# Decoder block on one core: zero products ahead of the first tokens, query and key weights halved by results, token means on TensorE, outer orders anew

### What does this kernel compute?

```python
n = _layernorm(x)                                  # 8 x 100 x 512
Q, K, V = proj(wq, bq), proj(wk, bk), proj(wv, bv) # 16 heads of 32
Q, K = rope(Q), rope(K)
pd = sigmoid(n.mean(axis=1) @ wd.T + bd)           # the token means
log_decay = log(1 - exp2(-5 - 8 * pd))
attn = softmax(Q @ K.T / sqrt(32) + clip(j - i, 0) * log_decay)
x = x + (silu(n @ wg.T + bg) * groupnorm(attn @ V)) @ wo.T + bo
x = x + cross_attention(_layernorm(x), ctx_1024)
n = _layernorm(x)
losses = mean((relu(n @ W_enc + b_enc) @ W_dec + b_dec - n) ** 2)   # per sequence, 8 experts
adp = connected_idx[argmin(losses)]
x = x + n @ W_base + b_base + relu(n @ W_down[adp] + b_down[adp]) @ W_up[adp] + b_up[adp]
```

### What was edited?

- TensorE runs 16 products with a tile of zeros (128 x 512) before the first step, and 4 more behind each of gn1, gn2 and gn3. Their results are not used. GpSimd sets the zeros and a column of ones first.
- Halves of wq and wk hold all 512 inputs and 256 results, and are laid out so in memory. Product Q with results j waits for half j alone.
- At each gn TensorE also multiplies each chunk of the tokens by the column of ones; VectorE copies the 32 columns of sums once, at gt7, in place of one reduction for each sequence.
- The loads of x for the self-attention stage count on three semaphores, one for each buffer, in place of one.
- FIRST and LAST are new orders for all five engines; the periods between are as before.

```diff
 FIRST = {
     "PE": """
-        gn0.0 gn1.0 gn2.0 gn3.0 gn4.0 Q0.0 gn5.0 gn6.0 Q1.0 Q2.0 gn7.0 V0.0 Q3.0 dp0.0 V1.0 G0.0 Q4.0 k0.0 G1.0 k1.0 Q5.0
+        gn0.0 gn1.0 gn2.0 gn3.0 Q0.0 gn4.0 Q1.0 gn5.0 gn6.0 Q2.0 gn7.0 Q3.0 V0.0 dp0.0 V1.0 Q4.0 G0.0 G1.0 k0.0 k1.0 G2.0
...
     "DVE": """
-        gs0.0 gv0.0 gs1.0 gt0.0 gv1.0 gs2.0 gw0.0 gv2.0 gt1.0 dec0.0 gt2.0 gw1.0 gt3.0 gs3.0 gt4.0 gv3.0 gw2.0 R0.0 gw3.0
-        gt5.0 gw4.0 gt6.0 gw5.0 R1.0 gt7.0 gw6.0 Vs0.0 gw7.0 R2.0 gw8.0 dp0.0 R3.0 gw9.0 Vs1.0 R4.0 dec2.0 pad0.0 dec3.0
...
+        gs0.0 gv0.0 gw0.0 gs1.0 gt0.0 gv1.0 gt1.0 gs2.0 dec0.0 gt2.0 gt3.0 gv2.0 gw1.0 gs3.0 gw2.0 gv3.0 gt4.0 R0.0 gw3.0
+        gt5.0 R1.0 gw4.0 gt6.0 gw5.0 gt7.0 R2.0 dp0.0 gw6.0 gw7.0 Vs0.0 dec2.0 R3.0 Vs1.0 gw8.0 dec3.0 gw9.0 dec4.0 pad0.0
...
     "SP": """
-        gx0.0 gc0.0 gx1.0 gl0.0 gx2.0 c0.0 smean.0 gl1.0 gl2.0 gx3.0 c1.0 gr0.0 c2.0 gl3.0 gl4.0 gl5.0 c3.0 c4.0 gl6.0
...
+        gx0.0 gl0.0 gx1.0 gc0.0 gx2.0 smean.0 gx3.0 gl1.0 gl2.0 c0.0 gr0.0 gl3.0 c1.0 smean.1 c2.0 gl4.0 gl5.0 c3.0 c4.0
...
 LAST = {
     "PE": """
-        smean.7 M0.6 v0.7 M1.6 svar.7 k0.7 M2.6 k1.7 M3.6 M4.6 W0.6 S0.6 S1.6 M5.6 k2.7 M6.6 sturn.7 S2.6 M7.6 O0.6
...
+        smean.7 k0.7 M0.6 v0.7 svar.7 M1.6 M2.6 k1.7 M3.6 M4.6 W0.6 M5.6 S0.6 S1.6 k2.7 M6.6 sturn.7 S2.6 O0.6 M7.6
...
+        zeros = view(xWo0, 0, (P, E), F16)
...
+        ones1 = sb("ones1", [T, 1], F32)
...
         def half(i):

             name, cut = ALLW[i // 2], slice(2 * (i % 2), 2 * (i % 2) + 2)
-            return d["w"][name][:, cut], wsplit[name][:, :, cut]
+            if name in ("wq", "wk"):
+
+                to = wsplit[name][:, :, :, 2 * P * (i % 2):2 * P * (i % 2 + 1)]
+                return d["w"][name][:, i % 2], astage[:, i % NSTA].rearrange("p a (b e) -> p (a b) e", b=2), to
+            return d["w"][name][:, cut], astage[:, i % NSTA], wsplit[name][:, :, cut]
...
-                sp.dma_start(x1[:, n % 3], d["x"][n]).then_inc(s_self[4], 16)
+                sp.dma_start(x1[:, n % 3], d["x"][n]).then_inc(s_xin[n % 3], 16)
...
+            pool.memset(zeros[:, :], 0.0).then_inc(a_zero, 1)
+            pool.memset(ones1[:, :], 1.0).then_inc(a_ones, 1)
...
                     dve.wait_ge(a_nhi, arg + 1)
-                    dve.tensor_reduce(nmean[:, :, arg], src, AX.X, ALU.add)
+                    if arg == B - 1:
+
+                        sums_at = ps[:, bank_of("dp", 0, 0), 0:C * B].rearrange("p (c b) -> p c b", b=B)
+                        dve.tensor_copy(nmean[:, :, :], sums_at)
...
+            def keep_busy(n):
+
+                for _ in range(n):
+                    pe.matmul(ps[:, 5, :], zeros[:, 0:P], zeros[:, :], start=True, stop=True)
+
+            pe.wait_ge(a_zero, 1)
+            keep_busy(16)
             pe.wait_ge(a_ident, 16)
+            pe.wait_ge(a_ones, 1)
...
                     for c in range(C):
-                        mm = pe.transpose(ps[:, bank, c * T:(c + 1) * T], antok[:, arg % 2, c * P:(c + 1) * P], ident[0:T, 0:T])
+                        pe.transpose(ps[:, bank, c * T:(c + 1) * T], antok[:, arg % 2, c * P:(c + 1) * P], ident[0:T, 0:T])
+                        at = c * B + arg
+                        mm = pe.matmul(ps[:, bank_of("dp", 0, 0), at:at + 1], antok[:, arg % 2, c * P:(c + 1) * P], ones1[:, 0:1],
+                                       start=True, stop=True)
                     mm.then_inc(a_tp, 1)
+                    if arg in (1, 2, 3):
+                        keep_busy(4)
                 elif task == "Q":
                     w, j, hf = QK[arg]
                     name = ("wq", "wk")[w]
                     after(pe, a_mul, arg - 1)
-                    pe.wait_ge(a_wlo, weights_in(name))
+                    pe.wait_ge(a_wlo, weights_in(name) - 1 + j)
```

More of the change, by code:

```diff
@@ new lines @@
+        dp1.0 Q5.0 sscore0.0 sscore1.0 G3.0 sscore2.0 V2.0 sscore3.0 Q6.0 k2.0 strans0.0 Q7.0 strans1.0 strans2.0 V3.0
+        sout0.0 V4.0 sscore0.1 sout1.0 strans3.0 G4.0 sout2.0 sout3.0 sscore1.1 sscore2.1 k3.0 sscore3.1 G5.0 smean.0 V5.0
+        v0.0 svar.0 k4.0 strans0.1 G6.0 V6.0 strans1.1 sturn.0 k5.0 sproj.0 sout0.1 sout1.1 strans2.1 v1.0 strans3.1
+        nturn.0 k6.0 nproj.0 sout2.1 sout3.1 k7.0 v2.0 v3.0 M0.0 smean.1 sscore0.2 sscore1.2 M1.0 k0.1 M2.0 v4.0 svar.1
+        M3.0 v5.0 M4.0 W0.0 v0.1 S0.0 sscore2.2 M5.0 k1.1 M6.0 S1.0 v1.1 M7.0 k2.1 M8.0 O0.0 sturn.1 k3.1 S2.0 M9.0
@@ L120 @@
+        sproj.1 W1.0 S3.0 O1.0 k4.1 S4.0 S5.0 M10.0 O2.0 O3.0 k5.1 M11.0 nturn.1 O4.0 strans0.2 S6.0 sscore3.2 M12.0 W2.0
+        S7.0 strans1.2 O5.0 M13.0 S8.0 O6.0 nproj.1 sout0.2 O7.0 S9.0 M14.0 v2.1 M15.0 S10.0 O8.0 O9.0 strans2.2 W3.0
+        S11.0 O10.0 S12.0 k6.1 O11.0 S13.0 sout1.2 v3.1 S14.0 O12.0 k7.1 strans3.2 sout2.2 v4.1 S15.0 sout3.2 O13.0 v5.1
+        O14.0 O15.0
     """.split(),
     "ACT": """
-        gs0.0 c0.0 gn0.0 c1.0 gn1.0 gt0.0 gs1.0 gt1.0 gw0.0 gn2.0 gs2.0 c2.0 gn3.0 gt2.0 gw1.0 gt3.0 gn4.0 gw2.0 gn5.0
@@ L123 @@
[L123 to L131, removed]
+        gs0.0 gw0.0 gn0.0 gn1.0 gt0.0 c0.0 gs1.0 gt1.0 c1.0 gn2.0 gn3.0 gt2.0 gs2.0 gt3.0 gw1.0 gn4.0 gw2.0 c2.0 gn5.0
@@ new lines @@
+        gs3.0 gt4.0 gn6.0 c3.0 gw3.0 gn7.0 gt5.0 c4.0 gt6.0 gw4.0 H0.0 gw5.0 c5.0 c6.0 gt7.0 gw6.0 H1.0 gw7.0 Vs0.0 H2.0
+        c7.0 dec2.0 gw8.0 c0.1 Vs1.0 gw9.0 H3.0 dec3.0 dec4.0 Gs0.0 k0.0 gw10.0 gw11.0 c1.1 k1.0 Gs1.0 Gs2.0 H4.0 gw12.0
+        c2.1 Gs3.0 gw13.0 Vs2.0 H5.0 sexp0.0 sexp1.0 c3.1 sexp2.0 k2.0 strans0.0 strans1.0 strans2.0 Vs3.0 sexp3.0
+        strans3.0 gw14.0 Vs4.0 c4.1 Gs4.0 sexp0.1 c5.1 sexp1.1 k3.0 H6.0 sdev.0 Gs5.0 Vs5.0 c6.1 v0.0 svar.0 k4.0 sexp2.1
+        strans0.1 H7.0 gw15.0 sexp3.1 sturn.0 Gs6.0 strans1.1 k5.0 Vs6.0 strans2.1 sln.0 gw16.0 nturn.0 c7.1 v1.0
@@ L132 @@
+        strans3.1 k6.0 nproj.0 k7.0 gw17.0 v2.0 v3.0 sdev.1 v4.0 k0.1 v5.0 c0.2 svar.1 W0.0 c1.2 v0.1 S0.0 k1.1 sexp0.2
+        S1.0 v1.1 k2.1 sturn.1 sexp1.2 k3.1 S2.0 sexp2.2 S3.0 W1.0 k4.1 sln.1 S4.0 S5.0 k5.1 nturn.1 strans0.2 S6.0 W2.0
+        c2.2 S7.0 strans1.2 S8.0 c3.2 nproj.1 S9.0 c4.2 v2.1 S10.0 strans2.2 W3.0 S11.0 S12.0 k6.1 c5.2 S13.0 sexp3.2 v3.1
+        S14.0 c6.2 k7.1 strans3.2 S15.0 v4.1 c7.2 v5.1
     """.split(),
     "DVE": """
-        gs0.0 gv0.0 gs1.0 gt0.0 gv1.0 gs2.0 gw0.0 gv2.0 gt1.0 dec0.0 gt2.0 gw1.0 gt3.0 gs3.0 gt4.0 gv3.0 gw2.0 R0.0 gw3.0
@@ L145 @@
-        sout3.2 v4.1 ssum.2 v5.1
+        gs0.0 gv0.0 gw0.0 gs1.0 gt0.0 gv1.0 gt1.0 gs2.0 dec0.0 gt2.0 gt3.0 gv2.0 gw1.0 gs3.0 gw2.0 gv3.0 gt4.0 R0.0 gw3.0
+        gt5.0 R1.0 gw4.0 gt6.0 gw5.0 gt7.0 R2.0 dp0.0 gw6.0 gw7.0 Vs0.0 dec2.0 R3.0 Vs1.0 gw8.0 dec3.0 gw9.0 dec4.0 pad0.0
+        Gs0.0 k0.0 R4.0 k1.0 dp1.0 gw10.0 Gs1.0 gw11.0 sscore0.0 Gs2.0 sscore1.0 smax0.0 R5.0 Vs2.0 sscore2.0 smax1.0
+        sscore3.0 smax2.0 R6.0 Gs3.0 smax3.0 strans0.0 k2.0 R7.0 strans1.0 Vs3.0 gw12.0 strans2.0 strans3.0 sscore0.1
@@ new lines @@
+        sout0.0 sout1.0 sout2.0 smax0.1 sout3.0 Vs4.0 Gs4.0 sscore1.1 smax1.1 ssum.0 sscore2.1 smean.0 k3.0 gw13.0 sdev.0
+        smax2.1 sscore3.1 Gs5.0 svar.0 Vs5.0 snew.0 k4.0 gw14.0 smax3.1 strans0.1 v0.0 sgate.0 sturn.0 gw15.0 Gs6.0
+        strans1.1 k5.0 sproj.0 sout0.1 snt.0 sout1.1 strans2.1 Vs6.0 nturn.0 strans3.1 v1.0 k6.0 gw16.0 nproj.0 sout2.1
+        sout3.1 k7.0 gw17.0 pad1.0 v2.0 ssum.1 M0.0 v3.0 M1.0 sscore0.2 smean.1 M2.0 sdev.1 svar.1 M3.0 X0.0 sscore1.2
+        k0.1 smax0.2 v4.0 v5.0 M4.0 smax1.2 v0.1 M5.0 sscore2.2 snew.1 M6.0 k1.1 M7.0 sgate.1 M8.0 k2.1 v1.1 sturn.1
@@ L146 @@
+        smax2.2 X1.0 k3.1 sproj.1 M9.0 k4.1 M10.0 O3.0 snt.1 M11.0 k5.1 nturn.1 X2.0 strans0.2 M12.0 sscore3.2 M13.0
+        strans1.2 O7.0 M14.0 nproj.1 sout0.2 M15.0 X3.0 v2.1 strans2.2 O11.0 smax3.2 sout1.2 k6.1 v3.1 strans3.2 sout2.2
+        k7.1 sout3.2 v4.1 ssum.2 v5.1 O15.0
     """.split(),
     "POOL": """
-        c0.0 c1.0 c2.0 c3.0 c4.0 c5.0 H0.0 c6.0 H1.0 c7.0 H2.0 c0.1 H3.0 sbias0.0 c1.1 H4.0 sbias1.0 sbias2.0 sbias3.0
-        c2.1 H5.0 sbias0.1 c3.1 sbias1.1 sbias2.1 sbv.0 c4.1 c5.1 sbias3.1 snew.0 sbias0.2 H6.0 c6.1 late0.0 sbias1.2 H7.0
@@ L150 @@
-        late1.0 sbias2.2 c7.1 sbv.1 c0.2 c1.2 snt.0 S0.0 S1.0 snew.1 S2.0 sbias3.2 c2.2 S3.0 S4.0 S5.0 S6.0 S7.0 c3.2 S8.0
-        S9.0 S10.0 S11.0 c4.2 S12.0 S13.0 c5.2 c6.2 S14.0 S15.0 snt.1 sbv.2 c7.2
+        c0.0 c1.0 c2.0 c3.0 c4.0 H0.0 c5.0 c6.0 H1.0 c7.0 H2.0 H3.0 c0.1 sbias0.0 sbias1.0 sbias2.0 sbias3.0 H4.0 c1.1
+        H5.0 c2.1 c3.1 sbias0.1 c4.1 sbias1.1 sbv.0 sbias2.1 sbias3.1 sbias0.2 c5.1 H6.0 c6.1 sbias1.2 snew.0 late0.0 H7.0
+        late1.0 sbv.1 c7.1 snt.0 c0.2 sbias2.2 S0.0 snew.1 c1.2 S1.0 S2.0 sbias3.2 S3.0 S4.0 S5.0 S6.0 c2.2 S7.0 S8.0 c3.2
@@ L152 @@
+        S9.0 S10.0 c4.2 S11.0 S12.0 c5.2 snt.1 S13.0 S14.0 c6.2 sbv.2 S15.0 c7.2
     """.split(),
     "SP": """
-        gx0.0 gc0.0 gx1.0 gl0.0 gx2.0 c0.0 smean.0 gl1.0 gl2.0 gx3.0 c1.0 gr0.0 c2.0 gl3.0 gl4.0 gl5.0 c3.0 c4.0 gl6.0
```

(47 more changed lines are left out.)

54 lines of the change are left out of this document (29 added, 25 removed).

### What does the profiler show before the change?

The page is one execution under the profiler, slowest core; times in us unless marked ns, Lnnn a source line. Parts: engine busy times, 40 slices in busy tenths (PEclk is TensorE's granted clock), DMA queues, the critical chain, the costliest instruction groups (busy, mean ns, idle before and its releaser), DMA issues.

```text
span 714.3 us, 17718 instructions
## 1 busy us (share of the span) xinstructions
PE 660.7 (92%) x6421; PEld 413.7 (58%) x6421; DVE 540.3 (76%) x1033; ACT 486.6 (68%) x1236; POOL 441.4 (62%) x488
## 2 busy tenths in 40 slices
...
GB/s 222 201 218 194 173 134 200 133 149 13 116 144 73 74 120 116 14 105 157 36 89 136 86 43 121 124 1 96 152 88 72 75 99 32 89 1 1 61 30 123
DMA packets 82291, 73.43 MB, mean 103 GB/s; under 512 B 45405, under 2 KB 71261, under 8 KB 82206
## 3 DMA queue, kind: packets, MB, share of 16 engines
...
## 4 chain that ended last, share of the span: by engine, by line
PE 60%; DVE 21%; POOL 7%; issue 6%; DMA 3%; ACT 2%; SPq 1%; DVEq 0%; POOLq 0%; ACTq 0%
PE b_ps L67 44%; DVE b_mx L1146 5%; PE b_ps L1470 4%; PE b_ps L1486 3%; PE b_ps L1498 3%; POOL b_late L725 2%; DMA b_self<-in_xt 2%; DVE b_late L1052 1%; DVE b_keys L1133 1%; PE b_ps L1546 1%; DVE k_xWq L1069 1%; PE b_ps L1500 1%; POOL k_ch L781 1%; POOL b_keys L770 1%; PE b_ps L1523 1%
## 5 line engine op out<-in xcount | busy, mean ns | idle before, releaser
L725 POOL TENSOR_TENSOR b_late<-b_late 128x300 f16<-128x300 f32 x256 | 199.7, 804 | 97.0 <-ACT b_late L899 96.5
L1146 DVE TENSOR_REDUCE b_mx<-b_ps 100x1 f32<-100x722 f32 x128 | 115.4, 902 | 27.4 <-PE b_ps L1470 26.3
L67 PE MATMUL b_ps<-k_xWkv,k_ch 128*128 128x512 f16 (+1 forms) x576 | 132.0, 379 | 0.0
L67 PE MATMUL b_ps<-k_ch,k_xWkv 128*128 128x361 f16 x768 | 129.9, 319 | 1.1 <-DVE k_xWkv L1052 1.0
L896 ACT ACTIVATE b_late<-b_ps 128x300 f32<-128x300 f32 x256 | 109.9, 429 | 23.8 <-PE b_ps L1486 22.8
L899 ACT ACTIVATE b_late<-b_ps 128x300 f16<-128x300 f32 x256 | 112.2, 438 | 1.9 <-PE b_ps L1498 1.2
L720 POOL TENSOR_TENSOR k_ch<-b_cst,k_ch 128x361 f16<-128x361 f32 x64 | 59.5, 930 | 81.7 <-ACT k_ch L862 81.7
L67 PEld LDWEIGHTS b_ps<-k_ch,k_xWkv 128*128 128x128 f16 x768 | 73.4, 98 | 42.9 <-DVE b_keys L1133 1.5
L67 PEld LDWEIGHTS b_ps<-k_xWkv,k_ch 128*128 128x128 f16 (+1 forms) x576 | 56.2, 101 | 56.9 <-issue 0.4
L67 PE MATMUL b_ps<-b_late 128*128 128x400 f16 (+2 forms) x360 | 73.8, 361 | 1.5 <-DVE b_late L1047 1.3
L1470 PE MATMUL b_ps<-b_late 96*128 96x361 f16 x256 | 61.9, 323 | 11.6 <-DVE b_mx L1146 10.0
...
## 6 DMA issues: line engine op xcount, KB each, us to landing
b_late<-b_keys SPq DMA_DIRECT2D x192, 90.2 KB, 2.2
...
b_late<-b_q SPq DMA_DIRECT2D x96, 25.0 KB, 1.9
...
```

Source lines behind the costliest of these rows:

```text
L67: mm = pe.matmul(out, stationary(a, c), moving(b, c), start=(start and i == 0), stop=(stop and i == len(steps) - 1))
L725: pool.tensor_tensor(pl[:, arg % 2, half, 0:T], p32[:, (2 * H * n + 2 * arg + t) % 3], ph[:, arg % 2, half, 0:T], ALU.subtract).then_inc(s ...
L1146: dve.tensor_reduce(mx[:, arg:arg + 1], ps[0:T, MX:MX + 2, 0:SH], AX.XY, ALU.max).then_inc(mx_done, 1)
```

### What were the times without the change?

| | |
|---|---|
| median of 3 runs | 715.68 us (712.3 to 716.83) |
| profiled execution | 716.1 us |
| its span in the trace | 714.3 us |
| TensorE products (PE) | 660.7 us busy, 92% of the span |
| VectorE (DVE) | 540.3 us, 76% |
| ScalarE (ACT) | 486.6 us, 68% |
| GpSimd (POOL) | 441.4 us, 62% |
| chain that ended last | PE 60%, DVE 21%, POOL 7%, issue 6%, DMA 3%, ACT 2% |

### What was predicted before the run?

The prediction took VectorE as the limit until 57.67 us, then TensorE. Gains of 3.9 + 1.5 + 1 = 6.4 us, with added TensorE work counted as nothing, took 715.7 to 709.3 us; range 703 to 715.5 us.

### What happened to the run time?

Run time went up by 0.63%.

The changed kernel took 719.45 us (median of 11 runs, 716.79 to 724.22) against 715.19 us for the kernel before (11 runs, 712.30 to 716.84). The ratio is 1.0063, with a 95% interval of 1.0038 to 1.0088: slower, by about 4.5 us. The profiled execution has a span of 717.1 us against 714.3.

A forecast was written before the change was run, and what follows sets the result against it.

The forecast's parts named there:

- until 57.67 us TensorE waits for others: First stage, up to 57.67 us: TensorE waits, the chain being almost wholly VectorE's from about 14.7 us; afterwards TensorE is the limit.
- The term of 3.9 us for the reductions: First stage, behind the token load: seven of eight token sums of 562 ns leave VectorE, one small copy replaces them; 3.9 us gained.
- 32 weight loads: TensorE, first stage: added loads of 188 ns, at most 6 us, in a stretch where it waits anyway; counted as nothing.
- The terms for the first query product: First stage, TensorE: start 3 to 5 us sooner than 24.08 us, zeros winning up to 2.2 us; 1.5 us counted for both.
- The term of 1 us for the new orders: Both ends of the kernel: new outer orders shift steps there; 1 us gained, give or take 4.
- The strongest way to the other side: New last order leaves TensorE waiting for VectorE or ScalarE; zeros and extra loads delay first transposes, eating the lead: 719 us.
- if the later stages keep that lead: Stages after the first: if they keep the lead from TensorE becoming the limit sooner, the end moves by as much.

### Why was the prediction wrong?

**The main cause of the measured outcome.** The token sums moved from VectorE to TensorE, which from its first query product on was as fully used and paid more for them. With the sums put back on VectorE and all else as changed, the kernel took 715.33 us in place of 719.45, a ratio of 0.9984 (0.9958 to 1.0010) to the kernel before against 1.0063 (1.0038 to 1.0088). And with nothing but this part put into the kernel before, it became slower: 716.84 us, ratio 1.0022 (1.0008 to 1.0036). By itself the part thus costs only about 0.2%; in the changed kernel, where its removal gives back the whole loss, it works together with the zeros and the new order of transfers, as told below.

**The step that failed: "until 57.67 us TensorE waits for others".** The prediction took VectorE for the limit of the first 57 us, because VectorE was busy 9.97 of 10 us at 40 to 50 us and the chain of waits ran through it, and it counted all added work on TensorE as nothing. From 24 us on TensorE had no room either. One window of the kernel before, from the first query product to the last product ahead of k0, the first context key product, and then its part from 30 us on (us; then busy us and count of TensorE products, of weight loads, VectorE, ScalarE, GpSimd; granted clock, DMA share, GB/s):

```profile
24.00:57.00 33.00, 32.30 (x177) 17.06 (x177) 30.43 (x46) 18.24 (x30) 11.73 (x9) 1.00 0.66 210
...
30.00:57.00 27.00, 26.38 (x156) 14.18 (x153) 26.47 (x35) 16.37 (x25) 10.04 (x7) 1.00 0.66 205
```

TensorE is busy 32.30 of 33.00 us. Some 2 us of that are slowness and not work: its first query product, up to 30.2 us, took 6.27 us where the same 24 products took 4.23 us later. From 30 us on the two engines are equally full, TensorE 26.38 and VectorE 26.47 of 27 us. The timeline of TensorE in the kernel before (start us, us, what), here from 46.53 us on, has the products back to back, so that this busy time is not an artefact of modelled ends:

```profile
46.53 0.36 PE L1435 MATMUL b_ps<-b_gate 128*16 128x8 f32 x8
46.82 2.76 PE L67 MATMUL b_ps<-b_late 128*128 128x512 f16 x12
49.52 0.39 PE L1428 MATMUL b_ps<-b_wrow,b_two_ones 33*128 33x512 f16 x1
49.83 6.83 PE L67 MATMUL b_ps<-b_late 128*128 128x512 f16 x36
57.67 2.02 PE L67 MATMUL b_ps<-k_ch,k_xWkv 128*128 128x361 f16 x12 [1.01 <-DVE k_xWkv L1052]
```

The longest wait in it is 1.01 us, and the only other one 0.28 us. These, and an earlier start of the first query product, were all that a lighter VectorE could give in this stretch. The window that the prediction itself rested on had the sign: TensorE 10.00 of 10.00 us at 40 to 50 us.

**The term of 3.9 us for the reductions** (seven of the eight token sums, taken off VectorE) was right as work and wrong as time. The eight reductions of 562 ns did leave VectorE. What the same sums cost on TensorE was mis-sized as well: 32 weight loads, "at most 6 us", counted as nothing. The trace of the changed kernel has 64 products by ones, two for each, with 64 weight loads, 10.7 us of TensorE's time. From one transpose with its products by ones to the next there are 0.285 us, as the first lines of a step at the full clock show (timeline of TensorE, changed kernel):

```profile
28.35 0.25 PE L1430 MATMUL b_ps<-ident,b_self 100*128 100x100 f32 x1
28.44 0.30 PE L1432 MATMUL b_ps<-b_ones,b_self 100*128 100x1 f32 x2
28.61 0.28 PE L1430 MATMUL b_ps<-ident,b_self 100*128 100x100 f32 x1
28.73 0.30 PE L1432 MATMUL b_ps<-b_ones,b_self 100*128 100x1 f32 x2
28.89 0.28 PE L1430 MATMUL b_ps<-ident,b_self 100*128 100x100 f32 x1
...
29.46 4.22 PE L67 MATMUL b_ps<-b_late 128*128 128x400 f16 x24
```

A step of four transposes takes 1.11 us (28.35 to 29.46). In the kernel before eight transposes, two steps, fit between two query products in 0.69 us:

```profile
30.19 0.85 PE L1408 MATMUL b_ps<-ident,b_self 100*128 100x100 f32 x8
30.88 0.33 PE L67 MATMUL b_ps<-b_late 128*128 128x400 f16 x1
```

So each step became longer by 0.76 us (1.11 less half of 0.69). Four of the steps stand behind the first query product in the new order: 3.0 us on an engine without a gap. The width of a product does not set this price: by these lines one token chunk's pair of one-column products adds about 0.2 us, more than two transposes of 100 columns (0.09 us each). That the weight loads set it was not tried by a run. The Trainium skill ("TensorE: Matmul & The Clock Gate", section "LDWEIGHTS (loading the stationary operand)") has a load's time go by the columns of the stationary operand; the trace agrees in so far as the one column comes with two loads of 128 columns, whose records have a mean of 242 ns.

With the sums back on VectorE the same stretch shows both prices. The step behind the first query product began at 24.01 us in place of 28.35, and the turns of tokens were short again; against that TensorE waited 2.69 us for VectorE ahead of the first value product, which then took 4.19 us, where the same 12 products took 2.75 us in the kernel without zeros and ones. k0 came at 57.79 us in place of 60.66. So VectorE was a limit as well, as predicted, but not the only one.

**The terms for the first query product** (sooner by 3 to 5 us, shorter by up to 2.2 us by the zeros, of which 1.5 us were counted) came out small: it started at 22.8 us in place of 24.1 and took 5.55 us in place of 6.29. In front of it stood 1.73 us of zeros between the third and the fourth turn of tokens and 1.73 us behind the fourth, and those turns ran at half the clock with their products by ones, 2.1 us each. With the zeros and no products by ones both gains came in full: it started at 19.95 us and took 4.22 us, but TensorE then waited 2.69 us for VectorE ahead of the first value product. With zeros and ones both left out it started at 19.69 us, as soon as predicted, but then took 6.78 us, and TensorE waited 2.78 us later on, ahead of the first value product. That kernel took 714.85 us, ratio 1.0001 (0.9978 to 1.0024).

**The term of 1 us for the new orders** is not seen, and its size is within the noise: that same kernel has the new orders and the new halves and is as fast as the kernel before, within 0.24%. In the changed kernel as a whole the new order of transfers did cost a wait. The stacks for the first score product are issued right behind a 512 KB half of wo and a 180 KB context piece and land a median of 6.3 us after their issue, against 3.6 us before, and TensorE stands 2.8 us: this is where the changed kernel, level with the kernel before at 64.4 us, fell behind. With the stacks issued first, the wait was gone, and the kernel took 718.31 us, ratio 1.0026 (1.0008 to 1.0044): 2.6 us less by the ratios, though the two intervals touch. With the sums on VectorE the wait shrank to 0.76 us by itself. And the wait is no condition for the loss: with the old orders and all other parts of the change the first score product was as late (74.8 us) without any wait for stacks, and the kernel took 718.30 us.

**The strongest way to the other side** (the new last order makes TensorE wait, and zeros and extra loads delay the first transposes and eat the lead: 719 us) held half of the mechanism. The extra loads did eat the lead, though more behind the first query product than ahead of it; of a loss by the last order no run shows anything. That its 719 us was met is therefore in part luck. It was treated as a tail, and the range ended at 715.5 us. Read as a condition on rows (is TensorE idle between 24 and 57 us?) it could have been decided beforehand.

**The condition "if the later stages keep that lead"** failed too. The changed kernel had no lead left to keep, but the kernel with the sums back on VectorE had: its TensorE had done the same first-stage steps at 61.57 us, where the kernel before took until 64.38. In the middle of the run nothing of it is left: one and the same copy on VectorE comes at 388.07 us there and at 387.89 us before. These are the two lines of the kernel with the sums back on VectorE:

```profile
61.57 0.39 PE L1449 MATMUL b_ps<-b_wrow,b_two_ones 33*128 33x512 f16 x1
...
388.07 0.17 DVE L1229 COPY b_small<-b_ps 100x16 f32<-100x16 f32 x1
```

Its time shows no gain that clears the interval (0.9984, 0.9958 to 1.0010). A lag, on the other hand, stayed: that of the changed kernel at the same copy is 4.22, 4.21 and 4.19 us in three periods one after another (at 267, 327 and 388 us of the kernel before).

What stays open: what the zeros cost or give by themselves, since the intervals with and without them overlap, with the ones and without (in one profiled execution of each, the zeros make that copy 1.5 us later when the ones are there, and 0.5 us when they are not); what the wait for the stacks costs by itself, since those intervals touch; how much of the loss comes from the granted clock of 0.51 up to 26 us and not from the added products themselves; and which waits between 62 and 270 us take away the lead of a first stage that ends sooner.
